# Self-attention step of a transformer layer: another order of values, scores and output tiles on TensorE

### Which function is being tuned?

```python
def _L0_attn_ref(x, Wq, Wk, Wv, Wo):           # x is layer-normalised; b=64, n=32, D=512
    H, HKV, HD, G = 16, 4, 128, 4
    q = (x @ Wq).reshape(b, n, H, HD).transpose(0, 2, 1, 3)
    k = (x @ Wk).reshape(b, m, HKV, HD).transpose(0, 2, 1, 3)
    v = (x @ Wv).reshape(b, m, HKV, HD).transpose(0, 2, 1, 3)
    q = q * cq + rotate_half(q) * cq
    k = k * ck + rotate_half(k) * ck
    k, v = jnp.repeat(k, G, axis=1), jnp.repeat(v, G, axis=1)
    attn = jax.nn.softmax(jnp.einsum('bhnd,bhmd->bhnm', q, k) * HD ** -0.5, axis=-1)
    out = jnp.einsum('bhnm,bhmd->bhnd', attn, v)
    return out.transpose(0, 2, 1, 3).reshape(b, n, H * HD) @ Wo
```

### Which lines change?

On TensorE the values of group i go between the V/K and the Q projections of group i+1; output tile 0 goes ahead of the scores, the others behind them; in the last such step the values of the last group go between output tiles 1 and 2. The value matmuls loop over tiles outside and sequences inside, and signal once, at the end. VectorE and ScalarE follow with their orders. The outputs of the last group go to other SBUF space (`last_hi`, `last_lo`).

```diff
--- before.py
+++ after.py
@@ -600,6 +600,7 @@
         row_max, row_sum, row_inv = sb("row_max", [P, NROW]), sb("row_sum", [P, NROW]), sb("row_inv", [P, NROW])
         ot_hi, ot_lo = sb("ot_hi", [P, GQ, GN], F32R), sb("ot_lo", [P, GQ, GN], F32R)
         stats3 = sb("stats3", [P, GT, 6])
+        last_hi, last_lo = xt_hi[:, :, 0:GN], xt_lo[:, :, 0:GN]
 
         proj = psum("proj", [P, 2, GN])
         vturn = psum("vturn", [P, GT, HD])
@@ -646,13 +647,14 @@
 
                 return 0 if isinstance(i, int) and i == 0 else 9 * i - 4
 
-            def project(i, kvh, g):
+            def project(i, kvh, g, these):
 
                 cols = slice(g * GN, (g + 1) * GN)
                 base = before(i)
                 parts = ([(wv_hi[:, :, :], wv_lo[:, :, :]), (wk_hi[:, :, :], wk_lo[:, :, :])]
                          + [(wq_hi[:, :, h, :], wq_lo[:, :, h, :]) for h in range(GQ)])
-                for n, (hi, lo) in enumerate(parts):
+                for n in these:
+                    hi, lo = parts[n]
                     pe.wait_ge(w_lo, NW * kvh + n + 1)
 
                     if n == 2:
@@ -689,42 +691,49 @@
                 pe.wait_ge(v_out, i + 1)
                 pe.wait_ge(o_lo, BPT * (i + 1))
                 pe.sem_inc(pe_hold, 1)
-                for j in range(BPT):
-                    rows = slice(j * SEQ, (j + 1) * SEQ)
-                    for t in range(GT):
-                        cols = slice(t * GQ * SEQ, (t + 1) * GQ * SEQ)
+                for t in range(GT):
+                    cols = slice(t * GQ * SEQ, (t + 1) * GQ * SEQ)
+                    for j in range(BPT):
+                        rows = slice(j * SEQ, (j + 1) * SEQ)
                         mm = pe.matmul(o[:, j, cols], v[rows, t, :], probt[rows, cols], start=True, stop=True)
-                    mm.then_inc(o_full, 1)
-
-            def project_out(i, kvh, last=False):
+                mm.then_inc(o_full, 1)
+
+            def project_out(i, kvh, tiles, last=False):
                 base = before(i + 1)
                 pe.wait_ge(wo_split_lo, kvh + 1)
                 pe.wait_ge(o_lo, BPT * (i + 2))
-                for t in range(GT):
+                for t in tiles:
                     pe.wait_ge(proj_out, base + t + (-1 if last else 4))
                     rows = slice(t * P, (t + 1) * P)
+                    out_hi, out_lo = (ot_hi, ot_lo) if not last else (last_hi, last_lo)
                     for h in range(GQ):
-                        mm = split_product(proj[:, t % 2, :], ot_hi[:, h, rows], ot_lo[:, h, rows],
+                        mm = split_product(proj[:, t % 2, :], out_hi[:, h, rows], out_lo[:, h, rows],
                                            wo_hi[:, h, :], wo_lo[:, h, :], h == 0, h == GQ - 1)
                     mm.then_inc(y_full, 1)
 
-            def step(i, kvh, g):
-                project(i + 1, kvh + (g + 1) // NG, (g + 1) % NG)
+            def step(i, kvh, g, last=False):
+                project(i + 1, kvh + (g + 1) // NG, (g + 1) % NG, (0, 1))
                 values(i)
+                project(i + 1, kvh + (g + 1) // NG, (g + 1) % NG, range(2, NW))
                 turn_values(i + 1)
+                project_out(i, kvh, [0])
                 scores(i + 1)
-                project_out(i, kvh)
-
-            project(0, 0, 0)
+                if last:
+                    project_out(i, kvh, [1])
+                    values(i + 1)
+                    project_out(i, kvh, [2, 3])
+                else:
+                    project_out(i, kvh, [1, 2, 3])
+
+            project(0, 0, 0, range(NW))
             turn_values(0)
             scores(0)
             with pe.Fori(0, KVH - 1) as kvh:
                 for g in range(NG):
                     step(kvh * NG + g, kvh, g)
             for g in range(NG - 1):
-                step(LAST - NG + 1 + g, KVH - 1, g)
-            values(LAST)
-            project_out(LAST, KVH - 1, last=True)
+                step(LAST - NG + 1 + g, KVH - 1, g, last=g == NG - 2)
+            project_out(LAST, KVH - 1, range(GT), last=True)
 
         @block.scalar
         def _(act):
@@ -755,17 +764,18 @@
                 act.wait_ge(shifted, i + 1)
                 act.activation(prob[:, :], prob[:, :], ACT.Exp, scale=ASCALE).then_inc(exp_done, 1)
 
-            def outputs_high(i):
+            def outputs_high(i, out_hi):
+                act.wait_ge(o_full, i + 1)
+                act.sem_inc(act_hold, 1)
                 for j in range(BPT):
-                    act.wait_ge(o_full, BPT * i + j + 1)
-                    to = ot_hi[:, :, :].rearrange("p h (t j q) -> p j t h q", t=GT, j=BPT)[:, j]
+                    to = out_hi[:, :, :].rearrange("p h (t j q) -> p j t h q", t=GT, j=BPT)[:, j]
                     act.activation(to, o[:, j, :].rearrange("p (t h q) -> p t h q", t=GT, h=GQ), ACT.Copy).then_inc(o_hi, 1)
 
             def step(i, kvh, g):
                 copy_vt(i + 1)
                 if g == 0:
                     split_o(kvh)
-                outputs_high(i)
+                outputs_high(i, ot_hi)
                 copy_v(i + 1)
                 more = not isinstance(kvh, int)
                 if g == NG - 2 and more:
@@ -788,7 +798,7 @@
                     step(kvh * NG + g, kvh, g)
             for g in range(NG - 1):
                 step(LAST - NG + 1 + g, KVH - 1, g)
-            outputs_high(LAST)
+            outputs_high(LAST, last_hi)
 
         @block.vector
         def _(dve):
@@ -804,9 +814,9 @@
                 dve.tensor_tensor(wo_lo[:, :, :], wo_raw, wo_hi[:, :, :].bitcast(F32),
                                   ALU.subtract).then_inc(wo_split_lo, 1)
 
-            def copy_qk(i):
-
-                for n in range(1 + GQ):
+            def copy_qk(i, these):
+
+                for n in these:
                     dve.wait_ge(qk_full, 5 * i + n + 1)
                     to = kt[:, :] if n == 0 else qt[:, n - 1, :]
                     dve.tensor_tensor(to.rearrange("p (b s) -> p b s", s=SEQ),
@@ -838,13 +848,13 @@
                 dve.tensor_tensor(per_row, per_row, row_inv[:, :, None].broadcast_to([P, NROW, SEQ]),
                                   ALU.mult).then_inc(s_norm, 1)
                 dve.wait_ge(s_norm, i + 1)
-                at_least(dve, o_full, BPT * i)
+                at_least(dve, o_full, i)
                 dve.transpose(probt[:, :], prob[:, :]).then_inc(probt_done, 1)
 
-            def outputs_low(i):
+            def outputs_low(i, out_hi, out_lo):
                 for j in range(BPT):
                     dve.wait_ge(o_hi, BPT * i + j + 1)
-                    to, hi = (m[:, :, :].rearrange("p h (t j q) -> p j t h q", t=GT, j=BPT)[:, j] for m in (ot_lo, ot_hi))
+                    to, hi = (m[:, :, :].rearrange("p h (t j q) -> p j t h q", t=GT, j=BPT)[:, j] for m in (out_lo, out_hi))
                     dve.tensor_tensor(to, o[:, j, :].rearrange("p (t h q) -> p t h q", t=GT, h=GQ),
                                       hi.bitcast(F32), ALU.subtract).then_inc(o_lo, 1)
 
@@ -868,16 +878,21 @@
                                       ALU.subtract, ALU.mult).then_inc(normed, 1)
 
             def step(i, kvh, g):
-                copy_qk(i + 1)
+                copy_qk(i + 1, [0])
+                outputs_low(i, ot_hi, ot_lo)
+                copy_qk(i + 1, [1])
                 if g == 0:
                     split_o(kvh)
-                outputs_low(i)
+                copy_qk(i + 1, range(2, 1 + GQ))
                 more = not isinstance(kvh, int)
                 if g == NG - 2 and more:
                     split_qkv(kvh + 1)
+                residual(i, g, [0])
                 shift(i + 1)
-                residual(i, g, range(0, GT // 2))
+                residual(i, g, [1])
                 normalise(i + 1)
+                if not more and g == NG - 2:
+                    outputs_low(LAST, last_hi, last_lo)
                 residual(i, g, range(GT // 2, GT))
                 if not more and g < NG - 2:
                     dve.wait_ge(proj_out, 9 * i + 14)
@@ -889,7 +904,7 @@
 
             dve.sem_inc(o_lo, BPT)
             split_qkv(0)
-            copy_qk(0)
+            copy_qk(0, range(1 + GQ))
             shift(0)
             normalise(0)
             with dve.Fori(0, KVH - 1) as kvh:
@@ -897,7 +912,6 @@
                     step(kvh * NG + g, kvh, g)
             for g in range(NG - 1):
                 step(LAST - NG + 1 + g, KVH - 1, g)
-            outputs_low(LAST)
             residual(LAST, NG - 1, [0])
             dve.wait_ge(proj_out, 9 * LAST + 5)
             moments3(NG - 2)
```

### Where does the old version spend its time?

How to read it: one execution, slowest core, us unless ns; L and a number is a source line. 1 busy time by engine, 2 the same in 40 slices (tenths; PEclk the granted TensorE clock), 3 DMA queues, 4 the chain that set the end, 5 groups by cost and what they waited for, 6 DMA issues and landing times. The chain is left out here.

```text
span 1196.3 us, 27704 instructions
## 1 busy us (share of the span) xinstructions
PE 1090.7 (91%) x11208; PEld 894.3 (75%) x11209; DVE 629.5 (53%) x1147; ACT 318.2 (27%) x522; POOL 137.6 (11%) x172
## 2 busy tenths in 40 slices
PE   5888888779999999999999999985799999999994
PEld 5777777567888878887888878753687787778883
DVE  4666777544345344533344355478546655664651
ACT  4222333222012111211111111132334443443431
POOL 0000000000000000000000000010133333333332
PEclk9888998789999999999999999997799999999998
DMA  7000020000110011001000010063536545663432
GB/s 242 11 7 7 5 92 1 3 2 2 53 37 1 2 54 36 1 2 37 21 33 1 1 36 36 36 225 123 174 57 159 133 100 145 158 165 57 94 54 35
DMA packets 45137, 72.96 MB, mean 61 GB/s; under 512 B 6400, under 2 KB 14720, under 8 KB 45056
## 3 DMA queue, kind: packets, MB, share of 16 engines
q1 hardware_dynamic: 28544, 43.53, 10.9%
q0 software_dynamic: 7920, 18.76, 8.5%
q10 hardware_dynamic: 8592, 9.44, 2.6%
HBM read 53.56 MB, written 18.16 MB: 60 GB/s over the span
## 5 line engine op out<-in xcount | busy, mean ns | idle before, releaser
L812 DVE TENSOR_TENSOR sa_qt<-sa_proj,consts 128x512 f32<-128x512 f32 x64 | 44.3, 692 | 134.9 <-PE sa_proj L643 134.9
L641 PE MATMUL sa_proj<-sa_wo_hi,sa_ot_hi 128*128 128x512 f32 x256 | 102.8, 402 | 4.9 <-issue 2.5
L643 PE MATMUL sa_proj<-xt_hi,sa_wq_lo 128*128 128x512 f32 x256 | 101.3, 396 | 0.0
L641 PE MATMUL sa_proj<-xt_hi,sa_wq_hi 128*128 128x512 f32 x256 | 101.2, 396 | 0.0
L642 PE MATMUL sa_proj<-xt_lo,sa_wq_hi 128*128 128x512 f32 x256 | 101.2, 396 | 0.0
L643 PE MATMUL sa_proj<-sa_wo_hi,sa_ot_lo 128*128 128x512 f32 x256 | 100.9, 394 | 0.0
L642 PE MATMUL sa_proj<-sa_wo_lo,sa_ot_hi 128*128 128x512 f32 x256 | 100.8, 394 | 0.0
L762 ACT ACTIVATE sa_ot_hi<-sa_o 128x512 fp32r<-128x512 f32 x64 | 36.2, 598 | 220.2 <-PE sa_o L696 220.2
L820 DVE TENSOR_TENSOR x<-sa_proj,x 128x512 f32<-128x512 f32 x64 | 43.7, 682 | 77.0 <-PE sa_proj L643 77.0
L1619 DVE TENSOR_TENSOR moe_at_lo<-moe_turn,moe_at_hi 128x512 fp32r<-128x512 f32 x35 | 24.1, 689 | 83.5 <-ACT moe_at_hi L1374 83.5
L636 POOL TENSOR_TENSOR rstd<-var,rsqrt_power 128x4 f32<-128x4 f32 x3 | 3.4, 1117 | 529.4 <-DVE var L860 529.4
(11 more groups left out here) (238 smaller groups left out, 2495.2 us busy)
## 6 DMA issues: line engine op xcount, KB each, us to landing
moe_gu_raw<-experts_dram SPq DMA_DIRECT2D x32, 512.0 KB, 4.0
moe_dn_raw<-experts_dram SPq DMA_DIRECT2D x16, 512.0 KB, 5.2
out_dram<-x SPq DMA_DIRECT2D x4, 1024.0 KB, 4.7
x<-x_dram SPq DMA_DIRECT2D x1, 3584.0 KB, 14.3
raw<-aq_dram ACTq DMA_DIRECT2D x3, 1024.0 KB, 5.3
raw<-ao_dram ACTq DMA_DIRECT2D x3, 1024.0 KB, 5.2
xn_dram<-x SPq DMA_DIRECT2D x3, 1024.0 KB, 12.4
raw<-xq_dram ACTq DMA_DIRECT2D x4, 256.0 KB, 6.0
```

The costliest lines, as they stand in the source:

```text
L641: pe.matmul(out, lhs_hi, rhs_hi, start=first, stop=False)
L643: return pe.matmul(out, lhs_lo, rhs_hi, start=False, stop=last)
L812: dve.tensor_tensor(to.rearrange("p (b s) -> p b s", s=SEQ), proj[:, (n + 1) % 2, :].rearrange("p (b s) -> p b s", s=SEQ), cos[:, None, :] ...
```

### How fast was the old version?

| | |
|---|---|
| time, median of 3 runs | 1199.84 us |
| the profiled execution | span 1196.3 us |
| TensorE busy, whole span | 1090.7 us (91%) |
| VectorE, ScalarE busy, whole span | 629.5 us (53%), 318.2 us (27%) |
| 330 to 790 us (460 us, inside the self-attention) | TensorE 454.09, VectorE 212.84, ScalarE 72.64 us busy |
| granted TensorE clock, 330 to 790 us | 1.00 |
| sa_proj matmuls, from wo_hi, ot_hi: mean of one | 402 ns |

### What was expected?

TensorE was taken to bound the self-attention stage. Value loop 20.3 us plus end of stage 3.4 us minus switches 1 us gave 22.7 us saved, so 1177 us, range 1166 to 1193.

### Faster or slower?

The edit saved 2.4% of the run time.

The kernel after takes 1172.49 us (median of 4 runs, 1169.97 to 1174.28), the kernel before, run beside it, 1201.38 us: a ratio of 0.9763, 95% interval 0.9745 to 0.9782, or 28.9 us less. The profiled execution has a span of 1168.2 us against 1196.3.

A forecast was written before the change was run, and what follows sets the result against it.

The forecast's parts named there:

- TensorE sets the time in this stage: Self-attention stage: TensorE is busy 454.09 of 460 us, so only less or faster TensorE work, or fewer gaps, pays.
- The reordering moves waits that are nearly empty, and is worth nothing: Self-attention steps: reordering scores, values and projections was priced at nothing, less about 0.1 us for each added switch.
- Row groups in turn overlap: 41 ns a record, 20.3 us: Value matmuls: tiles outermost take 1.3 us a step instead of 2.6, saving 20.3 us over 16 steps.
- The early last values save 3.4 us at the end: End of self-attention: ready output tiles after the last values save 1.59 us idle and 1.8 us slow running.
- At worst row groups do not overlap, and the split between the key and query copies makes the projection wait in every step: Values and projections: 0.5 us wait a step, 8 us lost against 3.4 gained, 1205 us; no chance of its own.
- More switches cost 1 us: Self-attention steps: two more switches per step at about 0.1 us each, 1 us lost likely, 3 us at most.

### Why was the prediction right in direction and near in size, and where it was wrong?

The forecast was 1177 us, 22.7 us less; measured were 1172.49 us, 28.9 us less.

**The main cause.** Each of the 16 value matmuls of a step works in only 32 of the array's 128 rows. Looped with tiles outermost they walk through the four row groups and overlap more, 34 ns a record instead of 86: a step's value stretch fell from 2.75 to 1.10 us, 16 x 1.65 = 26.4 us. This becomes time only because the reordering hides the splitting of the outputs (ScalarE makes their high part, VectorE the low) behind the query projections. The new loop alone, in the old order, took 1203.94 us (ratio 1.0034); the new order alone, with the old loop, 1202.76 us (1.0024); the two together 0.9763. From the first turning of V on TensorE to the last, 15 steps, the loop is worth 24.4 us in the new order (479.77 against 455.34 us) and nothing in the old (482.31 without it, 484.95 with it). The place of output tile 0 counts too: with the scores put back ahead of all output tiles, and all else as after, no wait for the outputs came back, but the kernel took 1189.01 us, 16.5 more. Of these, 6.6 us are waits of 0.44 us for the last query copy and 6.1 us four stops of TensorE whose cause stays open.

**"TensorE sets the time in this stage": right.** In the kernel after, TensorE is busy 369.49 of the 370 us from 330 to 700. But it holds with a condition that the page before didn't show: in a step without a wait, ScalarE and VectorE were done with the outputs only 0.3 us before TensorE needed them (463.10 and 463.39 us).

**"The reordering moves waits that are nearly empty, and is worth nothing": true of the reordering alone, wrong as a term of this sum, and the step that failed.** By itself the new order gained nothing (1202.76 us). But the forecast added the loop's gain to it as if the two were independent. Small waits in the old trace meant that the split of the outputs was just hidden. With the new loop alone it takes about 3.1 us from its start to the last low part (397.33 to 400.44), starts only when all values are done, and has only the V turn and the scores to hide behind. With 1.65 us taken out of the values, that cover was too short, and the waits before the output product grew from 5.0 to 28.9 us, 21.5 of them for the low outputs. A gain of 26.4 us hung on a step that the forecast priced at a loss of 1 us. That the total came out near is owed to both halves of the change being made together, not to the reasoning about them.

**"Row groups in turn overlap: 41 ns a record, 20.3 us": right in mechanism, too small in size.** It measured 34 ns. Part of the miss is a reading: 2.75 us for 32 records is 86 ns each, not 81, which at 41 ns would have given 23.0 us. The rest is the pace. The forecast scaled the pace of 32-column matmuls by four. That neighbours overlap there is in the trace of the kernel before: of the cross-attention's score records, whose row group the loop changes at each instruction, 142 start from 117.8 to 119.0 us, and the 128 self-attention scores, whose column group changes, from 428.7 to 429.8 us, both about 9 ns apart, while one record lasts 184 to 212 and 196 to 217 ns. The factor of four for the columns was the author's estimate; no run varies the columns alone. The starts of the value records show another pattern: four records, one in each row group, start within 0.02 us, and the next four follow about 0.11 us later, the distance that one row group alone keeps. With two row groups in turn a record took 52 ns (1185.3 us), with four 34, and with different PSUM banks but one row group about 110 ns at the full clock, as at the start of the old loop. So a change of bank alone does nothing, and the number of row groups in flight sets the pace; whether each also needs a bank of its own, as it has in every kernel here, was not run. The new loop is 2.5 times as fast as the old one (2.75 to 1.10 us), which kept 110 ns only at its two ends: between them 20 records started in 1.35 us (426.04 to 427.39), 68 ns each, and the mean was 86. Against one row group at a time it is 110 to 34 ns, 3.2 times.

**"The early last values save 3.4 us at the end": wrong.** From the last V turn to the experts it took 32.05 us before and 32.02 after; with the end alone put back 32.06 us and 1170.84 us in all. The values for the last group need a softmax that can't be ready so soon: TensorE waited 3.23 us for the probabilities instead of 3.37 for the split outputs, and either wait was followed by a lower granted clock (0.54 over the next 2.6 us with the early values, 0.72 from 746 to 752 us behind the late ones).

**"At worst row groups do not overlap, and the split between the key and query copies makes the projection wait in every step": neither happened.** The value stretch fell to 1.10 us, and in the kernel after TensorE has no wait for a query copy beyond 0.44 us in the first step. The loss by waiting that was feared sits in the old order, not in the new one.

**"More switches cost 1 us": about right.** With the new order and the old loop, a step without a wait took 32.62 us from one V turn to the next, against 32.56 in the kernel before: 0.06 us a step, 0.9 us in 15. The order alone still made the 15 steps 2.5 us shorter, because the four waits of the kernel before for the low outputs (3.3 us) vanish; the forecast had them at nothing. Counting terms in the 15 steps: 24.4 us from the loop and 2.5 from the order are the 27.0 us between the profiles (482.31 against 455.34). The end gave nothing, and the rest of the 28.9 us is less than the runs differ by. The forecast's errors pull both ways: the loop was priced 4.1 us too low (20.3 against 24.4), the order 3.5 us too low (-1 against 2.5) and the end 3.4 us too high.

### What carries over to other kernels?

Matmuls that fill only 32 rows of the array should be looped so that neighbours use different row groups (here 34 ns a record instead of 86; each wrote its own PSUM bank, and nothing else was tried); compare the distance of starts, not the durations, to see whether they overlap. Before making a stretch of the bounding engine shorter, ask what hides behind it: a chain on other engines with a wait near zero may have no reserve (here 0.3 us), and what is saved ahead of it comes back as waits (here 22.2 of 24.8 us) unless other ready work is moved into its place. Moving work earlier gains nothing if its own inputs come no earlier (here the end took 32.02 us instead of 32.05).

### What did the runs show of the hardware that was not expected?

- Alternating the value matmuls between two row groups gave 52 ns a record and between four 34 ns, so two groups already bring about two thirds of the gain (1.09 of 1.65 us a step).
- TensorE's granted clock fell to 0.50 in the middle of a value stretch in which the profile shows it busy for 2.94 of 3.0 us, after 2.8 us (2.63 of them busy) of matmuls in one row group at a time, in the run whose values alternate between banks and wait three times between the sequences.
- Behind the same wait of 3.23 us for the last probabilities, the old value loop ran with a granted clock of 0.52 over the 10 us from 767 to 777 us; with the new loop the clock was 0.54 for 2.6 us, 0.80 for the next 2.5 and 1.00 after that.
- With the fast value loop and the scores directly behind the V turn, the kernel had stops of 1.22, 1.00, 1.19 and 2.71 us with no visible releaser, the longest with 119 of 128 score records started. The three short ones lie 127.3 us apart, four steps, one in each pass of the loop over key/value heads. The loop alone, in the old order, had one such stop, of 1.37 us, within its last scores, after 119 of the 128 records too; the kernel before, with the scores in the same place and the slow loop, had none in its scores. One packet of the instruction queue, 0.02 MB, falls within the longest stop and none within the three short ones; whether code loading is the cause was not tested.
